# Local attention layers: query/key tiles of four heads with the rotary halves in two column blocks, regrouped by DMA

**Profiler page.** The page is one execution under the profiler, slowest core; times in us unless marked ns, Lnnn a source line. Parts: engine busy times, 40 slices in busy tenths (PEclk is TensorE's granted clock), DMA queues, the critical chain, the costliest instruction groups (busy, mean ns, idle before and its releaser), DMA issues. The chain is left out here.

```text
span 1186.6 us, 17617 instructions; the slowest of 8 cores (1182.0 to 1186.6 us)
## 1 busy us (share of the span) xinstructions
PE 975.6 (82%) x5604; PEld 651.9 (55%) x5604; DVE 815.6 (69%) x1414; ACT 605.1 (51%) x1272; POOL 445.3 (38%) x454
## 2 busy tenths in 40 slices
PE   6659888988998899977888988888788888886875
PEld 2335445544554455525665866666566666664754
DVE  2756785678567857546786878787877777864672
ACT  3414344434443444435564766657676576564641
POOL 1203663366437635543341433233233232321220
PEclk9969899989998999989998999999999899997885
DMA  6174115311631253214000030003003002100000
GB/s 197 29 162 85 27 40 126 84 27 39 131 71 27 55 119 73 103 52 135 1 2 1 1 120 7 1 1 126 1 2 125 1 2 87 39 2 0 1 1 5
DMA packets 31579, 62.53 MB, mean 53 GB/s; under 512 B 7584, under 2 KB 17022, under 8 KB 27518
## 3 DMA queue, kind: packets, MB, share of 16 engines
q1 hardware_dynamic: 31488, 61.40, 19.9%
HBM read 29.79 MB, written 0.13 MB: 25 GB/s over the span
## 5 line engine op out<-in xcount | busy, mean ns | idle before, releaser
L422 ACT ACTIVATE pt<-ps 128x460 f32<-128x460 f32 (+3 forms) x256 | 129.9, 521 | 215.6 <-PE ps L555 139.4
L348 POOL TENSOR_TENSOR keysum<-pt,keysum 128x460 f32<-128x460 f32 (+3 forms) x148 | 167.4, 1131 | 117.7 <-ACT pt L422 108.1
L1094 POOL TENSOR_TENSOR rot<-parts 128x192 f32<-128x192 f32 (+6 forms) x192 | 113.4, 593 | 244.1 <-DVE qk L1360 123.3
L1351 DVE SCALAR_TENSOR_TENSOR parts<-ps,qkcols,shared_c 128x224 f32<-128x224 f32 (+12 forms) x384 | 140.5, 411 | 90.1 <-ACT square L1118 79.9
L669 DVE TENSOR_REDUCE mpart<-ps 128x1 f32<-128x1024 f32 (+3 forms) x128 | 140.1, 1117 | 86.1 <-PE ps L529 77.5
L1102 POOL TENSOR_TENSOR probs<-probs,rden_l 96x1024 f32<-96x1024 f32 (+4 forms) x50 | 86.8, 1736 | 178.0 <-DVE rden_l L1382 178.0
L1203 PE MATMUL ps<-xa,shared_b 128*128 128x224 f32 (+12 forms) x384 | 107.8, 364 | 38.8 <-DVE parts L1351 19.3
L554 PE MATMUL ps<-qx,kx 128*128 128x460 f32 (+3 forms) x256 | 116.2, 454 | 18.1 <-ACT qm L440 9.9
L573 PE MATMUL ps<-pt,vv 128*64 128x460 f32 (+3 forms) x512 | 112.5, 552 | 0.0
L529 PE MATMUL ps<-kx,qx 128*128 128x512 f32 (+3 forms) x256 | 89.5, 436 | 26.6 <-DMA km<-shared_a 9.6
L1210 PE MATMUL ps<-square,pairones 128*128 128x224 f32 (+12 forms) x384 | 101.2, 347 | 2.6 <-DVEq L1394 1.1
(11 more groups left out here) (148 smaller groups left out, 1761.2 us busy)
## 6 DMA issues: line engine op xcount, KB each, us to landing
kx<-shared_a SPq DMA_DIRECT2D x24, 256.0 KB, 3.0
kx<-shared_b SPq DMA_DIRECT2D x24, 256.0 KB, 3.4
km<-shared_a SPq DMA_DIRECT2D x24, 256.0 KB, 4.0
shared_b<-in_Wqkv SPq DMA_DIRECT2D x6, 1024.0 KB, 7.1
shared_a<-in_turned SPq DMA_DIRECT2D x6, 1024.0 KB, 9.4
qx<-shared_c SPq DMA_DIRECT2D x64, 64.0 KB, 2.8
wv_l<-in_Wqkv SPq DMA_DIRECT2D x6, 512.0 KB, 10.1
wo_l<-in_Wo SPq DMA_DIRECT2D x6, 512.0 KB, 11.3
```

The lines of the kernel that those rows point to most:

```text
L348: nc.gpsimd.tensor_tensor(out, new, old, ALU.mult if first else ALU.add).then_inc(summed[False], 1)
L422: nc.scalar.activation(pt[:, (KB * n + kb) % PT_BUFFERS, q], score_bank(x)[:, q], ACT.Exp, scale=DH ** -0.5).then_inc(pt_ready, 1)
L1094: nc.gpsimd.tensor_tensor(rot[:, tile_no(p, i) % TILE_BUFFERS, 0:cols], parts[:, t % TILE_BUFFERS, 0, 0:cols], parts[:, t % TILE_BUFFERS, ...
L1351: ins = nc.vector.scalar_tensor_tensor(out=parts[:, t % TILE_BUFFERS, r, 0:cols], in0=src(use), scalar=qkcols[:, l % 2, k:k + 1], in1=tabl ...
```

**Old kernel.**

- time, median of 3 (lowest to highest): 1192.53 us (1191.96 to 1202.55)
- profiled execution: time, span of its slowest core: 1188.36 us, 1186.6 us
- busy: TensorE, VectorE, ScalarE, GpSimd: 975.6, 815.6, 605.1, 445.3 us
- local layers: first projection starts, end of the span: 536.04, 1186.6 us
- a weight load of 1,024 KB (`shared_b`): issue to landing, median: 7.1 us
- one DMA issue on SyncE around 531 us: mostly 0.4 to 0.5 us

**Task.**

```python
def rotate_half(x):
    x1, x2 = jnp.split(x, 2, -1)
    return jnp.concatenate([-x2, x1], -1)
def attn_layer(x, Wqkv, qs, ksc, Wo):
    q, k, v = jnp.split(x @ Wqkv, 3, -1)
    q, k, v = (sh(q), sh(k), sh(v))                  # [b, 16 heads, n, 64]
    q = l2norm(q) * qs
    k = l2norm(k) * ksc
    q = q * cos * scale + rotate_half(q) * sin * scale
    k = k * cos * inv + rotate_half(k) * sin * inv
    out = local_attention(q, k, v)                   # 8 * q.k, own and previous window, softmax
    return out.transpose(0, 2, 1, 3).reshape(b, n, INNER) @ Wo
for i in range(6):
    x = attn_layer(shift_tokens(x), Wqkv[i], q_scale[i], k_scale[i], Wo[i]) + x
    x = ffn_layer(shift_tokens(x), ln_g[i], ln_b[i], W1[i], b1[i], W2[i], b2[i]) + x
```

**Patch.** A tile now holds four heads of one role: its two column blocks carry the first and the second rotary half (32 rows for each head), so a phase has four tiles in place of eight and no swapped weights. The squares of the two halves are added on GpSimd (`norm2`) before the ones matmul. Rotary products read both halves at once, and GpSimd's sum reads the second product with its halves reversed. The learned scales and the sign are multiplied into tables by GpSimd, eight instructions a layer. The rescaled tile is written to `halfrows`, and for each pair of tiles (q and k of four heads) SyncE issues eight DMAs that regroup its rows into `qk`. These, like the weight loads, go from SyncE's list, in the order of the steps; weights for layer l + 2 are issued after layer l. `SLACK` goes from 3 to 5.

```diff
@@ load_qk @@
-    sp.dma_start(wqk[:, l % 2, :], io["Wqkv2"][l, :, 0:2 * INNER]).then_inc(arrived, 16)
-    sp.dma_start(wturn[:, l % 2, :], io["turned2"][l, :, :]).then_inc(arrived, 16)
+    for role in range(2):
+        for f in range(2):
+            split = io["Wqkv2"][l, :, role * INNER:(role + 1) * INNER].rearrange("d (h f e) -> d h f e", h=HEADS, f=2)
+            sp.dma_start(wqk[:, l % 2, 2 * role + f].rearrange("p (h e) -> p h e", h=HEADS), split[:, :, f, :]).then_inc(arrived, 16)
@@ sizes @@
-TILES = HEADS_AT_ONCE
+QUADS = HEADS_AT_ONCE // GROUP
+TILES = 2 * QUADS
-SLACK = 3
+SLACK = 5
@@ layers_steps @@
+        if k == 0 and l + 1 < DEPTH:
+            steps += [("tables", l + 1, 2 * (2 * s + g) + f) for f in range(2)]
@@ sync @@
+            def move(p, d):
+                quad, w = QUADS * p + d, tile_cols(p, 1)[1]
+                sp.wait_ge(rescaled, tile_no(p, 2 * d + 2))
+                if p >= PHASE_BUFFERS:
+                    sp.wait_ge(scores_full, sum(q <= p - PHASE_BUFFERS for q, _ in ITEMS2))
+                for r in range(GROUP):
+                    for f in range(2):
+                        row = DH * (r % 2) + HALF * f
+                        sp.dma_start(qk[row:row + HALF, p % PHASE_BUFFERS, 2 * d + r // 2, :, 0:w],
+                                     halfrows[HALF * r:HALF * r + HALF, quad % 2, :, f, 0:w]).then_inc(moved[quad % 2], 16)
+            load(0)
+            load(1)
+            for n, (kind, *args) in STEPS2:
+                if kind == "rescale" and args[1] % 2:
+                    move(args[0], args[1] // 2)
+                elif kind == "down" and args[1] == 1 and args[0] + 2 < DEPTH:
+                    sp.wait_ge(xa_ready, 1 + 2 * (args[0] + 1))
+                    load(args[0] + 2)
@@ gpsimd @@
+                nc.gpsimd.tensor_scalar(tables[l % 2][:, 2 * role + turned_part, f, 0:XCOLS - 1], raw_tables[:, 2 * role + turned_part, 0:XCOLS - 1],
+                                        qkcols[:, l, 2 * role + f:2 * role + f + 1], -1.0 if turned_part and f else 1.0, ALU.mult, ALU.mult)\
+                    .then_inc(tables_ready, 1)
@@ gpsimd, project @@
-                    nc.gpsimd.tensor_tensor(rot[:, tile_no(p, i) % TILE_BUFFERS, 0:cols], parts[:, t % TILE_BUFFERS, 0, 0:cols], parts[:, t % TILE_BUFFERS, 1, 0:cols], ALU.add)\
+                    gp.wait_ge(squared, t + 1)
+                    nc.gpsimd.tensor_tensor(norm2[:, u, 0:cols], square[:, t % 2, 0, 0:cols], square[:, t % 2, 1, 0:cols], ALU.add).then_inc(norm2_ready, 1)
+                    gp.wait_ge(pair_free[n["pair"] % 2], n["pair"] // 2 + 1)
+                    nc.gpsimd.tensor_tensor(rot[:, u, :, 0:cols], parts[:, u, 0, :, 0:cols], parts[:, u, 1, ::-1, 0:cols], ALU.add).then_inc(added, 1)
@@ scalar, project @@
-                    nc.scalar.activation(square[:, tile_no(p, i) % TILE_BUFFERS, 0:cols], left(n["pair"]), ACT.Square).then_inc(squared, 1)
+                    nc.scalar.activation(square[:, t % 2, :, 0:cols], halves(n["pair"]), ACT.Square).then_inc(squared, 1)
@@ tensor @@
-                    for out, w in ((left, wqk), (right, wturn)):
-                        mm = nc.tensor.matmul(out(use), w[:, l % 2, f:f + P], xa[l % 2][:, c0:c0 + cols], start=True, stop=True)
+                    for f in range(2):
+                        mm = nc.tensor.matmul(halves(use)[:, f, :], wqk[:, l % 2, i % 2 * 2 + f, quad:quad + P], xa[l % 2][:, c0:c0 + cols], start=True, stop=True)
-                    pe.wait_ge(squared, tile_no(p, i) + 1)
+                    pe.wait_ge(norm2_ready, tile_no(p, i) + 1)
-                        pe.wait_ge(rescaled, tile_no(p, TILES))
+                        for arrived in moved:
+                            pe.wait_ge(arrived, 16 * MOVE_DMAS * (p + 1))
@@ vector, project and rescale @@
-                    for r, src in ((0, left), (1, right)):
-                        k = 2 * (i % 2) + r
-                        ins = nc.vector.scalar_tensor_tensor(
-                            out=parts[:, t % TILE_BUFFERS, r, 0:cols], in0=src(use), scalar=qkcols[:, l % 2, k:k + 1],
-                            in1=tables[:, k, c0:c0 + cols], op0=ALU.mult, op1=ALU.mult)
+                    for r in range(2):
+                        ins = nc.vector.tensor_tensor(parts[:, t % TILE_BUFFERS, r, :, 0:cols], halves(use),
+                                                      tables[l % 2][:, 2 * (i % 2) + r, :, c0:c0 + cols], ALU.mult)
-                    nc.vector.scalar_tensor_tensor(out=qk[:, p % PHASE_BUFFERS, i, 0:cols], in0=rnorm[:, tile_no(p, i) % TILE_BUFFERS, 0:cols], scalar=1.0 / NORM_FLOOR,
-                                                   in1=rot[:, tile_no(p, i) % TILE_BUFFERS, 0:cols], op0=ALU.min, op1=ALU.mult).then_inc(rescaled, 1)
+                    if quad >= 2:
+                        v.wait_ge(moved[quad % 2], 16 * MOVE_DMAS * (quad // 2))
+                    nc.vector.scalar_tensor_tensor(out=halfrows[:, quad % 2, i % 2, :, 0:cols],
+                                                   in0=rnorm[:, tile_no(p, i) % TILE_BUFFERS, 0:cols].unsqueeze(1).to_broadcast([P, 2, cols]), scalar=1.0 / NORM_FLOOR,
+                                                   in1=rot[:, tile_no(p, i) % TILE_BUFFERS, :, 0:cols], op0=ALU.min, op1=ALU.mult).then_inc(rescaled, 1)
```

More of the change, by code:

```diff
@@ L145, in layer_weights @@
 def layer_weights(keep):
-    return (keep["shared_b"][:].rearrange("p (u f) -> p u f", u=2), keep["shared_a"][:].rearrange("p (u f) -> p u f", u=2),
-            keep["shared_c"])
+    return keep["shared_a"][:].rearrange("p (u k c) -> p u k c", u=2, k=4), keep["shared_c"]
 def load_qk(sp, io, keep, l):
-    wqk, wturn, _ = layer_weights(keep)
+    wqk, _ = layer_weights(keep)
     arrived = keep["qk_in"][l % 2]
-    sp.dma_start(keep["qkcols"][:, l % 2, :], io["qkcols"][l, :, :]).then_inc(arrived, 16)
-    sp.dma_start(wqk[:, l % 2, :], io["Wqkv2"][l, :, 0:2 * INNER]).then_inc(arrived, 16)
-    sp.dma_start(wturn[:, l % 2, :], io["turned2"][l, :, :]).then_inc(arrived, 16)
+    for role in range(2):
+        for f in range(2):
+            split = io["Wqkv2"][l, :, role * INNER:(role + 1) * INNER].rearrange("d (h f e) -> d h f e", h=HEADS, f=2)
+            sp.dma_start(wqk[:, l % 2, 2 * role + f].rearrange("p (h e) -> p h e", h=HEADS), split[:, :, f, :]).then_inc(arrived, 16)
 def load_first(sp, io, keep):
     sp.dma_start(keep["edge"][:], io["edge"]).then_inc(keep["tables_in"], 16)
-    sp.dma_start(keep["pairones"][:], io["pairones"]).then_inc(keep["tables_in"], 16)
-    for k in range(4):
+    for k in (0, 2):
         sp.dma_start(keep["shared_c"][:, k, :], io["rope2"][k]).then_inc(keep["tables_in"], 16)
+        for r in range(GROUP):
+            sp.dma_start(keep["shared_c"][HALF * r:HALF * r + HALF, k + 1, :], io["rope2"][k + 1, HALF:2 * HALF, :]).then_inc(keep["tables_in"], 16)
+    for r in range(GROUP):
+        sp.dma_start(keep["qkcols"][HALF * r:HALF * r + HALF], io["qkcols"][:, 0:HALF, :].rearrange("l p k -> p l k")).then_inc(keep["tables_in"], 16)
     load_qk(sp, io, keep, 0)
@@ L866, in layers_steps @@
     for j, (p, k) in enumerate(ITEMS2):
+        l, s, g = PHASES[p]
+        if k == 0 and l + 1 < DEPTH:
+            steps += [("tables", l + 1, 2 * (2 * s + g) + f) for f in range(2)]
         for place in range(SLOTS):
@@ L947, in windowed_layers @@
         xb = sb("xb", [P, XCOLS])
-        wqk, wturn, tables = layer_weights(keep)
+        wqk, raw_tables = layer_weights(keep)
+        tables = [keep["shared_b"][:].rearrange("p (k f c) -> p k f c", k=4, f=2), sb("tables1", [P, 4, 2, CH])]
         wv = sb("wv_l", [P, 2, INNER])
@@ L955, in windowed_layers @@
         means = sb("means", [P, P])
-        qkcols, pairones, edge, qk_in, tables_in = (keep[k] for k in ("qkcols", "pairones", "edge", "qk_in", "tables_in"))
+        qkcols, edge, qk_in, tables_in = (keep[k] for k in ("qkcols", "edge", "qk_in", "tables_in"))
+        headones = sb("headones", [P, P])
         maskq = sb("maskq", [BQ, 1 + len(BORDERS), BK])
@@ L959, in windowed_layers @@
         identb2 = sb("identb2", [P, P], BF16)
-        qk = sb("qk", [P, PHASE_BUFFERS, TILES, SPAN_MAX + WIN])
-        square = sb("square", [P, TILE_BUFFERS, SPAN_MAX + WIN])
+        qk = sb("qk", [P, PHASE_BUFFERS, PAIRS // 2, 2, SPAN_MAX + WIN])
+        halfrows = sb("halfrows", [P, 2, 2, 2, SPAN_MAX + WIN])
+        square = sb("square", [P, 2, 2, SPAN_MAX + WIN])
+        norm2 = sb("norm2", [P, TILE_BUFFERS, SPAN_MAX + WIN])
         logs = sb("logs", [P, SPAN_MAX + WIN])
         rnorm = sb("rnorm", [P, TILE_BUFFERS, SPAN_MAX + WIN])
-        parts = sb("parts", [P, TILE_BUFFERS, 2, SPAN_MAX + WIN])
-        rot = sb("rot", [P, TILE_BUFFERS, SPAN_MAX + WIN])
+        parts = sb("parts", [P, TILE_BUFFERS, 2, 2, SPAN_MAX + WIN])
+        rot = sb("rot", [P, TILE_BUFFERS, 2, SPAN_MAX + WIN])
         vb = sb("vb", [P, PROB_BUFFERS, CH])
@@ L975, in windowed_layers @@
```

(70 more changed lines are left out.)

**Outcome.** Run time went up by 8.6%.

The change made the kernel slower: 1298.56 us (median of 4 runs, 1292.13 to 1305.33), 1.0861 times the kernel before, 95% interval 1.0764 to 1.0959.

The account below looks back on a forecast made before the run. TensorE set the pace in the local layers, with VectorE becoming the pacer after the change. Some 95 us saved less 30 us for moves behind weight loads left 65: about 1127 us, range 1075 to 1180.

Parts of the forecast that it names:

- hidden by the slack, but bare at the first phase: Regrouping DMAs: eight issues plus about 2 us landing, near 6 us per pair of tiles, exposed only at the first phase.
- an allowance of 30 us in all: Moves waiting behind weight loads on the same queue: 5 to 10 us at each of five layers.
- the gain of 95 us: Local layers from 536 us on: less TensorE and VectorE work saves some 95 us over 640 us, before DMA costs.
- stretching a dense 60 us over 640 us: Dense 60 us of the local layers becomes about 51 at 84% VectorE share; applied to 640 us, some 95 us saved.
- GpSimd has room: GpSimd, busy 18.2 of a dense 60 us, can take 96 sums of about 0.6 us and the tables.
- The rival that it wrote down: Loads block moves some 30 us, GpSimd stalls in-order lists; six layers lose about 25 us each: about 1245 us; slower 0.12.

**Why the prediction was wrong.**

The forecast was 1127 us, faster; the kernel took 1298.56 us, slower by 8.6% (7.6% to 9.6%).

**Main cause: the row moves' issues, bare at every layer boundary.** The change regroups each pair of tiles by eight DMAs of 32 rows, 384 in all, from one list. Each holds SyncE for 0.586 us, so the 16 of a phase take 10.1 us in a row (852.62 to 862.75 us at one boundary); the last lands about 2 us after its issue starts, and only then do the scores start (864.24 us). With the moves left out and all else kept, the kernel took 1191.09 us, 0.9988 times the kernel before: they cost about 107 us, the whole loss. With the same bytes in a quarter as many DMAs it took 1221.37 us, so about 77 us of it is the number of issues. By the starts of the blocks' scores, 102 us apart at the last one, 13 us of the loss lie ahead of the first scores, 56 in the nine intervals that span a layer boundary, 18 in the nine behind those and 15 in the other 31.

**The step that failed first: "hidden by the slack, but bare at the first phase".** The prediction priced eight issues and a landing at near 6 us for a pair of tiles (6.7 by the measured 0.586 and 2.0 us; the kernel before already showed 0.574 us for an in-core DMA of 64 KB), then took them as hidden but for one phase, with an allowance of 30 us in all for waiting behind weight loads. Slack (slots left over ahead of a phase) hides a step only where a tile may run ahead. At a layer boundary it may not: the tiles need the FFN's output, their scores are the next thing to do, and these wait for both pairs, 16 issues. The kernel before showed the boundaries, as intervals of 21 to 37 us between the scores of two blocks where others take 6 to 16. These nine grew from 223.7 to 270.5 us, and the nine behind them from 87.7 to 113.6. With the slack put back to three slots the kernel took 1296.74 us, no difference.

**The cause that it named for the DMAs was not the one.** It feared weight loads ahead of the moves and allowed 30 us for them. With those loads issued after the moves the kernel took 1291.35 us, 7 us less and no clear difference (ratio 1.0833, 1.0810 to 1.0856, inside the changed kernel's 1.0764 to 1.0959).

**The clock, which it left out.** From 536 us on the granted clock fell from 0.93 to 0.79. After a 10 us wait for the moves two matmuls of 512 columns took 2.07 us at a granted clock of 0.55; 23 us later, at 1.00, they took 1.12. The matmuls that the change does not touch grew from 341 to 396 us in sum. With the moves out the clock was 0.85 in that stretch and TensorE busy for 25 us less than with them; with GpSimd's step out too the clock was 0.90.

**The second step that failed: the gain of 95 us.** The work saved was sized about right: of TensorE's projections and ones matmuls 155 us were forecast to go and 145 went, of VectorE's products and rescales 50 were forecast to go and 56 went, from 222 to 166 us (the forecast's own figures, 288 instructions fewer at 0.15 us, make 43). But these are busy times of groups, which overlap: TensorE's sum to 650 us where it was busy for 532, and its busy time fell by 22 us, or by 47 with the moves out; VectorE's fell by 39. And stretching a dense 60 us over 640 us failed: without the moves, with all those savings, the time was that of before. First, "GpSimd has room" weighed its busy share, and not that the new sum stands in each tile's chain between squares and ones matmul, where TensorE waited 59.6 us for it. With the moves out, giving that sum to TensorE brought the time from 1191.09 to 1143.86 us. Second, even then only 48 us came, not 95. They came mostly at the layer boundaries, whose nine intervals fell from 223.7 to 183.3 us; the other 40 took 363.9 us after 369.8, though from 536 us on TensorE was busy for 47 us less than before and VectorE for 40. What paces those 40 was not tried and stays open; that they hardly moved speaks against the sum of either engine's work.

**The rival that it wrote down** (loads block the moves, GpSimd stalls the lists, 1245 us) had the right sign, with a chance of 0.12 for slower, and too small a size. Of its mechanism GpSimd's place in the chain was right; the loads were not what held the moves.

The Trainium skill, in "DMA: Bandwidth & Descriptors", section "Issuing engines are not separate DMA queues", says that a sequencer's time to start a DMA "is usually small relative to the DMA itself". One issue here is 0.586 us against 2.0 us from issue to landing. But the sixteen of a phase follow one another for 10.1 us, while the last lands about 2 us after it starts, so at a layer boundary the issues are the larger part; the measurement decides. The same page of the Trainium skill, in "Rules for kernel authors", advises merging many small transfers into one large one. The runs agree: with a quarter as many DMAs for the same bytes the ratio was 1.0259 in place of 1.0861.

**What to carry to other kernels.**

Before moving work to DMAs, count the issues on the list that carries them and ask which consumer stands right behind the last one at the point where nothing can run ahead; there, the number of issues times the time of one, plus a landing, is the size of wait to expect (11.4 us by that sum here; the moves put off the first scores by 13.3 us and lengthened the nine later layer boundaries by 6.2 us each), and two more slots of slack did not hide it. An engine that is half idle can still lengthen a chain: ask who waits for its result, not how busy it is. A saving on the busiest engine need not shorten the span: without the moves TensorE was busy for 47 us less than in the kernel before, and the time was the same. So split the span at its barriers before scaling a dense stretch up.

**What was not expected of the hardware.**

An issue's time hardly went with its size: a DMA inside the core with 32 rows (56 KB at the commonest width) held SyncE for 0.586 us and landed in 2.0 us; with 128 rows (224 KB) 0.618 and 2.4 us. Weight loads could hold it longer, four of 256 KB in pieces of 128 bytes for 6.99 us; but in the kernel before, too, one load in such a row held it for 4.71 us (at 810.82 us), so it is not shown that the pieces are the reason.
